# Attention block on one core: where the causal mask of the first chunk's maximum pass is added

## The chip, the core and the metric

The kernel runs on one core of a Trainium2 chip. Five engines work side by side on it, each through its own list of instructions: TensorE (PE in the profile; PEld is its weight load), VectorE (DVE), ScalarE (ACT), GpSimd (POOL) and SyncE (SP), which here only issues DMAs. They wait for one another through semaphores. Matrix products land in PSUM, everything else lives in SBUF. The metric is the device time of the whole program in microseconds (us).

## What is computed

A transformer block on 2048 tokens of width 128, with 16 heads. The part that the change touches is causal attention:

```
Q = (x @ Wq.T).reshape(b, t, h, d)                # 16 heads, d = 8
latent_k = x @ Wk_down.T ; latent_v = x @ Wv_down.T
q_lat  = einsum('bthd,hdl->bthl', Q, q_to_latent)
logits = einsum('bthl,bsl->bhts', q_lat, latent_k) / sqrt(l)
logits = where(tril(ones((t, t))), logits, -1e30)
attn   = softmax(logits, axis=-1)
...
x = layernorm(x + attention(x)) ; x = layernorm(x + ffn(x))
```

The softmax needs the maximum of every row over the keys that the row may see. That maximum is computed in a pass of its own, and only there does a mask have to be *added* to scores; in the second pass the masked probabilities are set to zero.

## The kernel before

The 2048 queries are four chunks of 512 (chunk 0 to 3); a chunk and a head make a unit, 64 in all, in the order chunk by chunk. A unit of chunk c has 4(c+1) tiles. Each unit goes through two passes.

**Maximum pass.** `max_tile(i)` on PE (line 778) multiplies 128 queries with up to 512 keys of one chunk into one of four PSUM banks `s_all` (`S_RING` is 4), as four matmuls of 32 output rows each, which stand in four column groups of the array. The tiles on the diagonal have 128, 256, 384 and 512 keys, and their last 128 columns need the causal mask. In chunk 0 every tile is on the diagonal. There PE adds the mask with four more matmuls (line 798), identity times `mask`, into the bank's last 128 columns, and VectorE takes a plain maximum (`reduce_diagonal`, line 1068). In the chunks 1 to 3 VectorE adds the mask itself while it takes the maximum (line 1072, one instruction that writes `masked_scores` and one that reads the accumulator out to `tile_max`); tiles off the diagonal are reduced in pairs (line 1059). `negate_max(u)` closes a unit, GpSimd splits the result into three bf16 parts (`split_max`, lines 479 to 485), PE turns them (`turn_max`, line 864), and ScalarE copies them as extra rows into `q_aug` (`copy_max`, line 672).

**Second pass.** `score_tile(g)` on PE (line 811) makes the scores less the maximum in one of three banks `t_bank`, ScalarE takes the exponential (line 655), GpSimd zeroes the masked half of the unit's diagonal blocks (`mask_unit`, line 491), and PE multiplies with the values (line 818) into `o_bank`. PE may start a unit's diagonal values only when `mask_unit` is done.

What every engine does in which order is fixed by a slot number g: slot g holds the exponential of tile g, the maximum tiles that are due by then (`S_UP_TO`, 16 tiles ahead in chunk 0), value products six slots behind. The maximum pass of chunk 0's 64 tiles is over when the second pass is at its tile 48 or so. Once, at slot 40, VectorE also quantises the feed-forward weights (lines 1041 to 1050). In chunk 0 GpSimd presets rows of `k_aug` as well (line 462).

PE waits for a free score bank by `s_reduced`, VectorE for a filled one by `s_ready`:

```
if i >= S_RING:
    pe.wait_ge(s_reduced, REDUCED[i - S_RING])
...
dve.wait_ge(s_ready, i + 1)
```

## Time and profile before

| what | us |
|---|---|
| median of 3 runs (480.43 to 480.8) | 480.7 |
| the profiled execution | 479.41 |
| span of its trace | 477.7 |
| PE busy | 436.7 |
| DVE busy | 380.3 |
| ACT busy | 385.1 |
| POOL busy | 185.6 |

The profiled execution's own time is 1.7 us more than the span of its trace, and 1.3 us less than the median of the three runs. Times in the rows are counted from the start of the span. In them an engine's idle time is put down to what ended it ("<- PE" is a wait for PE); a group that is printed as one line with a count, such as "x4", has started at the time shown and is done at that time plus the duration. Matmuls overlap: four of them in four column groups run at once, so that the *start to start* distance, not the duration, tells what a group costs. The first 22 us are loading and projection, chunk 0 fills the span to about 67 us, and from about 460 us the tail runs.

### The profile page before, as it was taken

Reading aid. Unit: us, or ns where it says so; the run is one execution under the profiler, and the core shown is the slowest. Engines: PE = TensorE matmul, PEld = TensorE weight load, DVE = VectorE, ACT = ScalarE, POOL = GpSimd, SP = SyncE. Lnnn points to the kernel's source line nnn. Section 1 sums busy time; section 2 is a strip of 40 time slices with the busy share of each in tenths; the row PEclk is TensorE's granted clock in tenths of the full one; section 3 lists DMA queues with packets and bytes.
Section 4 is the critical chain, followed back from the end, with each engine's and each line's share of the span. In section 5 each row is a group of like instructions: output and inputs, shape, how many; then the busy total and the mean of one; then the engine's idle time right before and its main releaser. Section 6 shows DMA issues by size and latency. Waiting matters only on the chain.

```text
span 477.7 us, 25586 instructions
## 1 busy us (share of the span) xinstructions
PE 436.7 (91%) x10948; PEld 291.6 (61%) x10948; DVE 380.3 (80%) x836; ACT 385.1 (81%) x818; POOL 185.6 (39%) x517
## 2 busy tenths in 40 slices
PE   5499988999999989999999999999999999999971
PEld 1366755766676657566666665666666766767460
DVE  4466897789898898888989898889798998988007
ACT  3178877888988869898888887789898898989952
POOL 6247873666866222363522121124325211112101
PEclk9799999999999999999999999999999999999986
DMA  4482212130312200110100101000100000000000
GB/s 142 132 218 56 54 52 63 28 84 5 75 47 76 53 3 3 25 32 3 55 25 6 51 3 52 5 3 3 52 5 3 26 3 3 4 4 3 3 3 22
DMA packets 10576, 17.75 MB, mean 37 GB/s; under 512 B 1488, under 2 KB 7008, under 8 KB 10464
## 3 DMA queue, kind: packets, MB, share of 16 engines
q1 hardware_dynamic: 9776, 15.10, 11.7%
q8 instruction: 86, 1.41, 1.2%
q0 software_dynamic: 192, 0.52, 0.4%
q10 hardware_dynamic: 496, 0.51, 0.4%
q14 instruction: 26, 0.21, 0.2%
HBM read 11.78 MB, written 4.19 MB: 33 GB/s over the span
## 4 chain that ended last, share of the span: by engine, by line
PE 69%; ACT 12%; DVE 8%; issue 5%; POOL 2%; DMA 2%; SPq 1%; ACTq 1%; DVEq 0%; POOLq 0%
PE t_bank L811 21%; PE o_bank L818 20%; PE s_all L794 20%; ACT probs L655 8%; DVE tile_max L1059 4%; ACT q_aug L672 2%; PE t_bank L765 2%; PE t_bank L872 1%; PE t_bank L874 1%; PE t_bank L864 1%; PE t_bank L894 1%; POOL y L542 1%; DMA q2l_sb<-in_q2lT 1%; PE t_bank L883 1%; PE t_bank L774 1%
## 5 line engine op out<-in xcount | busy, mean ns | idle before, releaser
L655 ACT ACTIVATE probs<-t_bank 128x512 f32<-128x512 f32 (+3 forms) x640 | 317.2, 534 | 54.0 <-PE t_bank L811 38.5
L794 PE MATMUL s_all<-k_aug,q_aug 72*32 72x512 bf16 (+3 forms) x2560 | 239.3, 351 | 12.4 <-DMA k_aug<-k_parts 4.6
L811 PE MATMUL t_bank<-q_aug,k_aug 99*32 99x512 bf16 (+3 forms) x2560 | 245.0, 349 | 4.7 <-ACT q_aug L672 4.2
L1059 DVE TENSOR_REDUCE tile_max<-s_all 128x2 f32<-128x1024 f32 x192 | 228.4, 1218 | 25.5 <-PE s_all L794 23.1
L818 PE MATMUL o_bank<-probs,v_head 128*32 128x128 f32 x4352 | 228.0, 272 | 6.0 <-issue 5.0
L818 PEld LDWEIGHTS o_bank<-probs,v_head 128*32 128x32 f32 x4352 | 142.1, 110 | 60.5 <-issue 8.4
L794 PEld LDWEIGHTS s_all<-k_aug,q_aug 72*32 72x32 bf16 x2560 | 75.8, 96 | 48.4 <-DVE tile_max L1059 26.3
L1072 DVE CUSTOM_DVE_ANT_0 masked_scores<-s_all,mask 128x128 bf16<-128x128 f32 x192 | 86.0, 487 | 18.5 <-PE s_all L794 11.9
L811 PEld LDWEIGHTS t_bank<-q_aug,k_aug 99*32 99x32 bf16 x2560 | 76.8, 94 | 31.5 <-ACT q_aug L672 13.8
L479 POOL CAST max_parts<-neg_max 128x4 bf16<-128x4 f32 x64 | 12.4, 194 | 125.3 <-DVE neg_max L1078 125.2
L491 POOL TENSOR_SCALAR_AFFINE_SELECT probs<-probs 128x512 f32<-128x512 f32 x64 | 40.8, 638 | 45.3 <-ACT probs L655 28.3
L1068 DVE TENSOR_REDUCE tile_max<-s_all 128x1 f32<-128x128 f32 (+1 forms) x64 | 29.2, 484 | 17.5 <-PE s_all L798 16.6
L672 ACT ACTIVATE q_aug<-t_bank 3x512 bf16<-3x512 f32 x64 | 37.6, 587 | 2.6 <-PE t_bank L864 1.0
L525 POOL TENSOR_TENSOR heads_q<-turned,inverse 128x96 f32<-128x96 f32 (+1 forms) x23 | 7.8, 338 | 66.8 <-DVE inverse L1087 66.6
L864 PE MATMUL t_bank<-ident_b,max_parts 128*3 128x128 bf16 x256 | 25.0, 220 | 0.0
L864 PEld LDWEIGHTS t_bank<-ident_b,max_parts 128*3 128x3 bf16 x256 | 17.0, 85 | 9.9 <-issue 1.4
L1087 DVE RECIPROCAL inverse<-turned 128x12 f32<-128x12 f32 (+1 forms) x24 | 5.1, 211 | 21.1 <-ACT turned L668 21.1
L798 PE MATMUL s_all<-mask,ident_b 128*32 128x128 bf16 x256 | 19.0, 232 | 0.4 <-issue 0.4
L471 POOL COPY v_head<-v_all 128x32 f32<-128x32 f32 (+3 forms) x64 | 16.1, 252 | 0.0
L1072 DVE DVE_READ_ACCUMULATOR2_ANT tile_max<- 128x1 f32 x192 | 16.0, 83 | 0.0
L485 POOL TENSOR_TENSOR max_parts<-max_rest,max_parts 128x4 bf16<-128x4 f32 x64 | 13.3, 208 | 5.1
L481 POOL TENSOR_TENSOR max_rest<-neg_max,max_parts 128x4 f32<-128x4 f32 x64 | 13.2, 206 | 5.4
(116 smaller groups left out, 263.5 us busy)
## 6 DMA issues: line engine op xcount, KB each, us to landing
q_aug<-q_parts_dram SPq DMA_DIRECT2D x15, 288.0 KB
k_aug<-k_parts_dram SPq DMA_DIRECT2D x45, 96.0 KB
q_parts_dram<-q_parts SPq DMA_DIRECT2D x10, 128.0 KB, 2.6
k_parts_dram<-k_parts SPq DMA_DIRECT2D x9, 128.0 KB, 3.3
xT_sb<-in_xT SPq DMA_DIRECT2D x3, 256.0 KB, 3.5
out<-z SPq DMA_DIRECT2D x3, 256.0 KB, 4.0
xT_sb<-in_xT ACTq DMA_DIRECT2D x1, 256.0 KB, 3.2
q_parts_dram<-q_parts POOLq DMA_DIRECT2D x2, 128.0 KB, 2.5
```

Of the source, the lines that this page charges most:

```text
L471: pool.tensor_copy(v_head[:, s, 0:n, b * D:(b + 1) * D], v_all[:, 0:n, h * D:(h + 1) * D]).then_inc(v_ready, 1)
L491: pool.affine_select(out=d, in_=d, compare_op=ALU.is_ge, fill=0.0, base=0, pattern=[[0, BC], [1, BT]], channel_multiplier=-1).then_inc(mas ...
L655: act.activation(probs[:, p + o:p + CW], t_bank[BANK_T[g] % T_RING][:, o:CW], ACT.Exp).then_inc(t_exped, 1)
L672: act.activation(q_aug[MAX_ROW:MAXED, u % Q_RING, :], t_bank[BANK_M[u] % T_RING][TURN_ROW:TURN_ROW + PARTS, :], ACT.Copy).then_inc(max_cop ...
L794: mm = pe.matmul(s_bank[i % S_RING][m:m + COL, 0:w], q_aug[0:ROWS, u % Q_RING, r * BT + m:r * BT + m + COL], keys, start=True, stop=c > 0)
L798: mm = pe.matmul(s_bank[i % S_RING][m:m + COL, w - BT:w], ident_b[:, m:m + COL], mask[:, CW - BT:], start=False, stop=True)
L811: mm = pe.matmul(bank[m:m + COL, o:CW], k_aug[0:MAXED, j // BC, h, j % BC * BT + m:j % BC * BT + m + COL], q_aug[0:MAXED, u % Q_RING, o:CW ...
L818: return pe.matmul(to, v_head[:, v_slot(UNITS[u][1]), g - F[u], :], probs[:, p:p + BT], start=start, stop=stop)
L864: mm = pe.matmul(bank[TURN_ROW:TURN_ROW + PARTS, r * BT:(r + 1) * BT], max_parts[:, u % M_RING, r, 0:PARTS], ident_b[:], start=True, stop= ...
L1059: dve.tensor_reduce(tile_max[:, u % M_RING, r:r + 2, cc], scores, AX.X, ALU.max).then_inc(s_reduced, 1)
L1068: dve.tensor_reduce(tile_max[:, u % M_RING, r, c:c + 1], s_bank[i % S_RING][:, 0:w], AX.X, ALU.max).then_inc(s_reduced, 1)
L1072: dve.tensor_tensor_reduce(masked_scores[:, r % 2, 0:w], s_bank[i % S_RING][:, 0:w], mask[:, CW - w:], 1.0, -3.0e38, ALU.add, ALU.max, til ...
```

## The change

The four mask matmuls of every tile of chunk 0 are taken out of `max_tile`, and `reduce_diagonal` takes the branch of the other chunks for chunk 0 too. The wait on `s_reduced` for the tile two before, which guards the two buffers `masked_scores`, is left out for the first two tiles only.

```diff
@@ max_tile
                 for m in range(0, BT, COL):
                     mm = pe.matmul(s_bank[i % S_RING][m:m + COL, 0:w], q_aug[0:ROWS, u % Q_RING, r * BT + m:r * BT + m + COL],
-                                   keys, start=True, stop=c > 0)
-                if c == 0:
-                    for m in range(0, BT, COL):
-                        mm = pe.matmul(s_bank[i % S_RING][m:m + COL, w - BT:w], ident_b[:, m:m + COL], mask[:, CW - BT:],
-                                       start=False, stop=True)
+                                   keys, start=True, stop=True)
                 mm.then_inc(s_ready, 1)
@@ reduce_diagonal
                 dve.wait_ge(s_ready, i + 1)
-                if c == 0:
-                    dve.tensor_reduce(tile_max[:, u % M_RING, r, c:c + 1], s_bank[i % S_RING][:, 0:w], AX.X,
-                                      ALU.max).then_inc(s_reduced, 1)
-                    return
-                dve.wait_ge(s_reduced, REDUCED[i - 2])
+                if i >= 2:
+                    dve.wait_ge(s_reduced, REDUCED[i - 2])
                 dve.tensor_tensor_reduce(masked_scores[:, r % 2, 0:w], s_bank[i % S_RING][:, 0:w], mask[:, CW - w:], 1.0,
                                          -3.0e38, ALU.add, ALU.max, tile_max[:, u % M_RING, r, c:c + 1]).then_inc(s_reduced, 1)
```

On PE, a piece of the steady part of chunk 0, before (line 811 is a score tile of the second pass, 794 a tile of the maximum pass, 798 its mask, 818 values):

```order
L811 MATMUL t_bank<-q_aug,k_aug 32x256 x4
L794 MATMUL s_all<-k_aug,q_aug 32x384 x4
L798 MATMUL s_all<-mask,ident_b 32x128 x4
L811 MATMUL t_bank<-q_aug,k_aug 32x128 x4
L794 MATMUL s_all<-k_aug,q_aug 32x512 x4
L798 MATMUL s_all<-mask,ident_b 32x128 x4
L818 MATMUL o_bank<-probs,v_head 32x128 x4
```

and after, where the lines are numbered four lower (807 is 811, 814 is 818):

```order
L807 MATMUL t_bank<-q_aug,k_aug 32x256 x4
L794 MATMUL s_all<-k_aug,q_aug 32x384 x4
L807 MATMUL t_bank<-q_aug,k_aug 32x128 x4
L794 MATMUL s_all<-k_aug,q_aug 32x512 x4
L814 MATMUL o_bank<-probs,v_head 32x128 x4
```

The row of four mask matmuls behind each tile is gone, and nothing else has changed its place; over the kernel that is 64 such rows.

On VectorE, the end of one unit of chunk 0 and the start of the next, before (1078 is `negate_max`, 1087 an inversion of the softmax sums):

```order
L1068 TENSOR_REDUCE tile_max<-s_all 128x1 [waits s_ready] x3
L1087 RECIPROCAL inverse<-turned 128x12 [waits sums_taken]
L1068 TENSOR_REDUCE tile_max<-s_all 128x1 [waits s_ready]
L1078 TENSOR_REDUCE neg_max<-tile_max 128x4 [waits s_reduced]
L1068 TENSOR_REDUCE tile_max<-s_all 128x1 [waits s_ready] x4
```

and after (1065 is the masked reduction with its read-out, 1080 the inversion, 1071 `negate_max`):

```order
L1065 ISA masked_scores,tile_max<-s_all,mask 128x128 [waits s_reduced,s_ready]
L1065 ISA tile_max 128x1
L1065 ISA masked_scores,tile_max<-s_all,mask 128x256 [waits s_reduced,s_ready]
L1065 ISA tile_max 128x1
L1065 ISA masked_scores,tile_max<-s_all,mask 128x384 [waits s_reduced,s_ready]
L1065 ISA tile_max 128x1
L1080 RECIPROCAL inverse<-turned 128x12 [waits sums_taken]
L1065 ISA masked_scores,tile_max<-s_all,mask 128x512 [waits s_reduced,s_ready]
L1065 ISA tile_max 128x1
L1071 TENSOR_REDUCE neg_max<-tile_max 128x4 [waits s_reduced]
```

Each reduction has become two instructions, and each but the first two waits for a second semaphore. The lists of ScalarE, GpSimd and SyncE are the same before and after.

## Rows read from the trace of the kernel before

**Rows 1.** The page, busy time, share and instructions of each engine.

```profile
PE 436.7 (91%) x10948; PEld 291.6 (61%) x10948; DVE 380.3 (80%) x836; ACT 385.1 (81%) x818; POOL 185.6 (39%) x517
```

**Rows 2.** Windows, a period of three units: length, busy us (count) per engine, clock, DMA.

```profile
49.06:56.88 7.82, 7.63 (x243) 5.54 (x235) 6.00 (x17) 6.94 (x18) 7.13 (x23) 1.00 0.26 68
```

**Rows 3.** Chain of waits, shares by line, of 22:40, then 40:55, then 55:72 us.

```profile
by line: PE t_bank L765 27.5%; PE s_all L794 18.3%; PE t_bank L774 15.0%; PE s_all L798 7.6%; ACT whole L624 6.7%; PE t_bank L811 6.2%; PE o_bank L818 6.1%; issue 5.7%; ACT probs L655 3.1%; ACT q_parts L616 2.9%; PE t_bank L864 2.2%
...
by line: ACT probs L655 35.4%; ACT q_aug L672 18.1%; PE t_bank L811 13.8%; issue 7.1%; PE o_bank L818 7.1%; PE s_all L794 6.5%; PE t_bank L872 5.7%; PE t_bank L864 3.7%; PE t_bank L874 2.6%; PE s_all L798 2.2%; ACTq L654 0.6%
...
by line: ACT probs L655 15.1%; PE s_all L794 11.5%; PE o_bank L818 11.2%; DVE tile_max L1068 10.6%; PE t_bank L811 10.0%; DVE w L1043 6.0%; issue 5.9%; ACT q_aug L672 5.4%; DVE w_t L1047 4.5%; DVE w_t L1042 4.1%; PE s_all L798 3.4%; DVE w_t
```

**Rows 4.** Chain of waits in order of time, around the quantisation: start us, us, what.

```profile
58.10 1.17 DVE tile_max L1068 x2
...
59.45 0.20 DVE tile_max L1068
...
63.87 0.43 DVE tile_max L1068
```

**Rows 5.** Waits in 56.9:68 us: who for whom, us, times, longest.

```profile
PE s_all L794 <- DVE tile_max L1068: 1.6, 1, 1.6
```

**Rows 6.** Waits in 15:85 us, same columns.

```profile
PE s_all L794 <- DMA k_aug<-k_parts_dram: 2.8, 1, 2.8
```

**Rows 7.** Groups, the page: busy us, mean ns, idle before and its releaser.

```profile
L798 PE MATMUL s_all<-mask,ident_b 128*32 128x128 bf16 x256 | 19.0, 232 | 0.4 <-issue 0.4
```

**Rows 8.** Timeline of PE at 51 us: start us, us, engine, line, operation.

```profile
51.03 0.24 PE L794 MATMUL s_all<-k_aug,q_aug 72*32 72x128 bf16 x4
51.09 0.24 PE L798 MATMUL s_all<-mask,ident_b 128*32 128x128 bf16 x4
51.15 0.40 PE L818 MATMUL o_bank<-probs,v_head 128*32 128x128 f32 x8
```

**Rows 9.** Waits in 41:56.9 us, same columns.

```profile
ACT probs L655 <- PE t_bank L811: 1.4, 3, 0.5
```

**Rows 10.** Groups of DVE by shape: busy us, mean ns, idle before and its releaser.

```profile
L1072 DVE CUSTOM_DVE_ANT_0 masked_scores<-s_all,mask 128x512 bf16<-128x512 f32 x48 | 32.7, 682 | 1.0 <-PE s_all L794 0.7
...
L1072 DVE DVE_READ_ACCUMULATOR2_ANT tile_max<- 128x1 f32 x192 | 16.0, 83 | 0.0
L1068 DVE TENSOR_REDUCE tile_max<-s_all 128x1 f32<-128x512 f32 x16 | 10.8, 673 | 0.0
```

**Rows 11.** Timeline of DVE: three plain reductions to `negate_max`, then the masked ones.

```profile
63.87 1.49 DVE L1068 TENSOR_REDUCE tile_max<-s_all 128x1 f32<-128x256 f32 x3
65.39 0.16 DVE L1078 TENSOR_REDUCE neg_max<-tile_max 128x4 f32<-128x4 f32 x1
...
70.04 0.08 DVE L1072 DVE_READ_ACCUMULATOR2_ANT tile_max<- 128x1 f32 x1
70.04 0.42 DVE L1072 CUSTOM_DVE_ANT_0 masked_scores<-s_all,mask 128x256 bf16<-128x256 f32 x1
...
71.59 0.16 DVE L1078 TENSOR_REDUCE neg_max<-tile_max 128x4 f32<-128x8 f32 x1
```

**Rows 12.** Timeline of POOL in chunk 0; in brackets idle time before and its releaser.

```profile
43.38 0.64 POOL L491 TENSOR_SCALAR_AFFINE_SELECT probs<-probs 128x512 f32<-128x512 f32 x1 [0.64 <-ACT probs L655]
...
57.17 0.64 POOL L491 TENSOR_SCALAR_AFFINE_SELECT probs<-probs 128x512 f32<-128x512 f32 x1
...
65.61 0.20 POOL L479 CAST max_parts<-neg_max 128x4 bf16<-128x4 f32 x1 [1.47 <-DVE neg_max L1078]
```

**Rows 13.** Window of POOL alone: length, busy us (instructions), clock, DMA share, GB/s.

```profile
43.38:58.27 14.89, 13.61 (x40) 1.00 0.32 84
```

**Rows 14.** Timeline of PE at 58 us, the values that need that mask.

```profile
58.27 0.39 PE L818 MATMUL o_bank<-probs,v_head 128*32 128x128 f32 x8
```

**Rows 15.** Windows, same columns as rows 2, two stretches before 30 us.

```profile
22.20:25.60 3.40, 3.40 (x56) 1.62 (x48) 1.91 (x6) 0.69 (x2) 0.79 (x4) 0.51 0.80 174
25.60:29.00 3.40, 3.09 (x60) 1.88 (x55) 2.13 (x6) 1.97 (x4) 0.94 (x5) 0.99 0.94 210
```

## The prediction, made before the changed kernel was run

> **What bounds the kernel now.** I read first the busy shares [rows 1]: PE leads with 91%, DVE and ACT stand at 80 and 81%. A saving on PE may therefore count, work moved to DVE may not matter, but these are averages over the whole kernel and the change lies in one stage only: line 798 runs in chunk 0's maximum pass, from 16 to 66 us, and nothing after that differs. So the second view is the window of one period in that stage, 7.82 us for three units [rows 2]: PE busy 7.63, POOL 7.13, ACT 6.94, DVE 6.00. PE is nearly full, POOL and ACT stand close behind it, and only DVE has room (1.82 us in 12 tiles). The third view is the chain of waits of the stage, cut in three pieces [rows 3]: from 22 to 40 us it is nearly all PE (projections, maximum tiles, values); from 40 to 55 us ACT holds more than half of it (exponentials and the copies of the maximum) and PE the rest; from 55 to 72 us it is mixed, with a stretch of DVE from 58.10 to 64.3 us, where the weights are quantised and PE waits 1.6 us for a free score bank [rows 4, 5]. Before 22 us PE waits 2.8 us for unit 1's keys by DMA [rows 6], and what unit 0 saves there is lost in that wait.
>
> **What is removed.** 256 matmuls, 64 groups of four [rows 7]. Their mean of 232 ns is not the price: four run at once and the next group follows closely. In the timeline a group starts at 51.09, after the tile's own at 51.03, and the values behind it start at 51.15 [rows 8]. So a group costs about 0.055 us of PE time at the full clock, and all 64 cost 64 x 0.055 = 3.5 us. That is the upper end of the saving. The likely one is what lies on the chain: 7.6% of 18 us = 1.37 us, 2.2% of 15 us = 0.33 us, 3.4% of 17 us = 0.58 us, together 2.28 us [rows 3].
>
> Does the next engine let that through? From 22 to 40 us PE is alone on the chain, so yes. From 40 to 58 us ACT is the partner: it waits 1.4 us for score tiles in 41 to 56.9 us, in 3 waits of up to 0.5 [rows 9]. Two periods lie there, and the chain's mask share in them is 0.33 us to 55 us and, of the 0.58 us after it, what is left when the four groups behind 64.3 us (4 x 0.06) are taken off, 0.34 us: together 0.67 us, less than these waits hold. The mask matmuls also stand *between* a maximum tile and its `s_ready`; DVE gets each tile one group (0.055 us) sooner.
>
> **What is added.** On DVE 64 plain reductions become 64 masked ones with a read-out. By duration it is 673 ns against 682 ns for 512 columns [rows 10]. The read-out takes 83 ns, but it starts at 70.04 together with the next tile's instruction [rows 11], so it is hidden when a tile follows. Start to start: three plain reductions (256, 384 and 512 columns) from 63.87 to `negate_max` at 65.39 take 1.52 us, the masked ones of the same widths from 70.04 to 71.59 take 1.55 us [rows 11], the exposed last read-out and all waits on the tile two before included. That is 0.01 us a tile; I take 0.015, half as much again, since no tile of 128 columns is among them. 64 x 0.015 = 1 us of DVE in all, of which 12 x 0.015 = 0.2 us a period lies in DVE's 1.82 us of room [rows 2]. Should that room be gone, each tile costs its 0.015. On the chain are only the four tiles around the quantisation [rows 4]: 4 x 0.015 = 0.06 us. The bounds: nothing, if the difference is not there, and the full 0.083 us a tile if every read-out were exposed, which is 4 x 0.083 = 0.33 us on the chain and 1.0 us a period beside it. The added wait on `s_reduced` queues behind it only DVE's own next reductions, and through them `negate_max` and PE's free banks; the tile that it waits for is two back and done by then, as in [rows 11], so I take it at nothing.
>
> The Trainium skill speaks against this, "VectorE: DVE Perf Modes", section "The DRAIN you can't avoid": the next DVE operation does not start until the pipe is empty, so that the count of operations matters and not that of the semaphores. By it the 64 added read-outs would cost their full time, and my sum would come out 0.27 us higher. The trace does not agree for this pair, since the read-out and the next tile both start at 70.04 [rows 11].
>
> **GpSimd, the hidden limit.** POOL waits 0.64 us for ACT before 43.38, and from there on it has no idle time until it waits 1.47 us for DVE at 65.61 [rows 12]: between, one instruction follows the other, busy 13.61 of 14.89 us up to 58.27 with only the short gaps between instructions [rows 13], and its work does not get less. If PE and ACT get faster after 43.38, POOL does not. It gives PE the masked probabilities: the one that ends at 57.17 + 0.64 = 57.81 is needed by the values at 58.27 [rows 12, 14], 0.46 us to spare. What PE gains between 43.38 and 58.27 is the 0.67 us from above, so PE would meet a wait of about 0.2 us there. But it meets it behind the maximum tile that DVE waits for at 58.10, and PE idles 1.6 us for DVE a little later [rows 4, 5]; the wait is hidden by that. In the same way POOL's own 1.47 us of idle time takes up that it falls back.
>
> **The sum**, against the profiled execution of 479.41 us (span 477.7): saved 2.28, given back 0.06, so 2.2 us and **477.2 us** for such an execution. The median of the runs was 1.3 us higher, 480.7, and the work is the same, so the forecast for the median is 480.7 - 2.2 = **478.5 us**, 0.46% less. A measurement of this kernel tells about 0.2%, here 1 us, from no change.
>
> **The rivals.**
>
> *PE counts in full.* Around 36, 39, 48 and 56 us tiles of several kinds interleave in the four column groups, and the chain then credits line 798 with less than it takes. If all 64 groups were on the path, and those of the slow clock more, 3.5 us go: 477.2 us. Against it stand the ACT stretches. Chance 0.13.
>
> *GpSimd and ACT cap it.* If POOL's back-to-back list really ends the wait for all that comes after 43.38, the gain is what came before, 1.37 us, less the 0.06: 1.3 us, 479.4 us. For it speaks the slack of only 0.46 us, against it the 1.6 us of idle PE right behind. Chance 0.12.
>
> *The clock stays low for longer.* From 22.2 to 25.6 us the granted clock is 0.51, that is the lower level of 1.2 GHz, after a stretch in which PE mostly waited for the DMA; in the next 3.4 us it is 0.99, the level of 2.4 GHz, with PE busy 3.09 us [rows 15]. The change takes matmuls out just there. If the second stretch ran at the lower level too, half of these 3.09 us, 1.5 us, would be lost, and 0.7 us remain: 480.0 us, no change by the measurement. Against it: PE has the projections to do there and stays busy without the masks. Chance 0.15.
>
> *VectorE becomes the bound.* In chunk 0 POOL is busy 7.13 of 7.82 us [rows 2], far more than later, where the masked reductions were timed, and DVE would now read `mask` and write `masked_scores` in SBUF beside it. DVE has 1.82 us of room in 12 tiles, 0.15 us a tile; from there on it decides the period. At 0.22 us a tile some 48 tiles of chunk 0 in such periods cost 48 x 0.07 = 3.4 us, which is more than the 2.3 us saved, by 1.1 us: 481.8 us, slower. Against it: the two timed stretches lie at 64 to 72 us [rows 11], where GpSimd is at work as well, and even the fully exposed read-out stays at 0.083. Chance 0.08.
>
> The forecast itself, 2.2 us saved, 1.7 to 2.8 about, has the rest, 0.52.
>
> **How the numbers follow.** Faster by over 0.2% are the forecast, the full count and the cap: 0.52 + 0.13 + 0.12 = 0.77. Within 0.2% is the clock: 0.15. Slower is VectorE: 0.08. The range must leave out no more than 2 in 10: from 476.9 (the full count with a little for the slow clock) to 480.2 (the clock's case with 0.2 to spare) it leaves out VectorE's case and the thin ends.
>
> **What the changed profile would show.** No row of line 798; PE busy less by up to about 3 us and its instructions by 256. The first paired reduction of chunk 1 stands 2.2 us earlier than before if the forecast holds, 1.4 us of it reached by 40 us. The masked reductions in chunk 0 keep 682 ns for 512 columns, and the next tile starts with the read-out. GpSimd still has no idle time from about 42 us on, and a short wait of PE for line 491 at about 56 us may appear. A granted clock near 0.5 beyond 25.6 us would show the clock's case; DVE at over 7.5 us in a period would show VectorE's. The prediction is wrong if the gain made by 67 us is there but not at the end, or if the stretch from 22 to 40 us gets no shorter.

## The result, and the profile after

| | kernel before | changed kernel |
|---|---|---|
| median | 480.75 us (477.91 to 482.20, 8 executions) | 478.05 us (475.99 to 478.58, 8 executions) |
| ratio | | 0.9945, 95% interval 0.9923 to 0.9967 |
| the profiled execution | 479.41 us | 478.03 us |
| span of its trace | 477.7 us | 476.3 us |

The changed kernel is faster by 2.7 us, 0.55%; 478.5 us had been forecast. The two profiled executions, however, lie only 1.4 us apart. Both the 2.7 and the 1.4 have to be explained, and the second turned out to be the harder one.

The page of the changed kernel, its busy line, answers to [rows 1], and its groups of line 1065 (the masked reduction; it is line 1072 of before) to [rows 10]:

```profile
PE 435.6 (91%) x10692; PEld 287.8 (60%) x10692; DVE 381.1 (80%) x900; ACT 384.9 (81%) x818; POOL 185.5 (39%) x517
...
L1065 DVE CUSTOM_DVE_ANT_0 masked_scores<-s_all,mask 128x512 bf16<-128x512 f32 x64 | 43.5, 680 | 1.1 <-PE s_all L794 0.9
L1065 DVE DVE_READ_ACCUMULATOR2_ANT tile_max<- 128x1 f32 x256 | 21.3, 83 | 0.1
```

PE has 256 matmuls less and 1.1 us less busy time, DVE 64 instructions more and 0.8 us more busy time. Of 512 columns there are 64 masked reductions in place of 48, and their mean is 680 ns, so the 16 of chunk 0 cost what the others do. What sets the time is not in these sums. The same period of three units as in [rows 2], second-pass tiles 24 to 36, now reads (length, then busy us and count of PE, PEld, DVE, ACT and POOL, granted clock, DMA share, GB/s; PE's own tile 24 starts 0.7 us ahead of the window in both kernels):

```profile
47.19:54.81 7.62, 7.34 (x192) 4.86 (x186) 6.07 (x29) 6.92 (x18) 7.01 (x21) 1.00 0.25 69
```

It takes 7.62 us where it took 7.82. Twelve mask groups are gone from it, which at the 0.055 us of [rows 8] would be 0.66 us; 0.2 us of that arrived. DVE has 6.07 us of work in place of 6.00 and is far from the end of the period.

Where the gain is made can be read from the starts of the second pass's score tiles in the timelines of PE. Before, for tiles 0, 12, 44, 48 and 64 of the second pass (start us, us, engine, line, operation, in brackets idle time before and its releaser):

```profile
26.74 0.43 PE L811 MATMUL t_bank<-q_aug,k_aug 99*32 99x512 bf16 x3
40.67 0.40 PE L811 MATMUL t_bank<-q_aug,k_aug 99*32 99x512 bf16 x4 [0.48 <-ACT q_aug L672]
60.88 0.40 PE L811 MATMUL t_bank<-q_aug,k_aug 99*32 99x512 bf16 x4
65.91 0.39 PE L811 MATMUL t_bank<-q_aug,k_aug 99*32 99x512 bf16 x4
76.80 0.40 PE L811 MATMUL t_bank<-q_aug,k_aug 99*32 99x512 bf16 x4 [0.40 <-ACT q_aug L672]
```

The same five tiles of the changed kernel:

```profile
26.50 0.43 PE L807 MATMUL t_bank<-q_aug,k_aug 99*32 99x512 bf16 x3
39.12 0.40 PE L807 MATMUL t_bank<-q_aug,k_aug 99*32 99x512 bf16 x4 [0.34 <-ACT q_aug L672]
58.79 0.40 PE L807 MATMUL t_bank<-q_aug,k_aug 99*32 99x512 bf16 x4 [0.25 <-ACT q_aug L672]
63.80 0.54 PE L807 MATMUL t_bank<-q_aug,k_aug 99*32 99x512 bf16 x4
75.99 0.40 PE L807 MATMUL t_bank<-q_aug,k_aug 99*32 99x512 bf16 x4 [0.40 <-ACT q_aug L672]
```

Tile by tile the changed kernel is 0.24, 1.55, 2.09 and 2.11 us ahead, and then, at tile 64, only 0.81 us. So 2.1 us were made by the end of the maximum pass of chunk 0, close to what was forecast, and 1.3 us were lost right behind it. The windows of the changed kernel say how, first the stretch in which the weights are quantised and then the next:

```profile
60.50:63.90 3.40, 1.82 (x52) 1.23 (x55) 3.26 (x13) 1.44 (x5) 2.13 (x6) 1.00 0.00 0
63.90:67.30 3.40, 3.40 (x54) 2.28 (x50) 2.75 (x9) 1.89 (x4) 2.90 (x10) 0.50 0.54 143
```

and of before the same pair:

```profile
62.50:65.90 3.40, 1.81 (x64) 1.35 (x64) 3.26 (x9) 1.50 (x5) 1.84 (x5) 1.00 0.00 0
65.90:69.30 3.40, 3.40 (x95) 2.08 (x88) 3.37 (x7) 2.77 (x7) 2.99 (x10) 1.00 0.43 119
```

In both, PE is busy for little more than half of the first stretch, because it waits for DVE. Behind it the granted clock is 0.50 in the changed kernel's trace, the level of 1.2 GHz, and 1.00 in that of before: 54 matmuls in 3.4 us in place of 95. From tile 64 to the last score tile another 0.4 us went. In that stretch PE stood idle for 0.26 us at 127.8 us for "issue", that is for nothing that the profile shows, between the matmuls of one tile. In the tail 1.0 us came back, since the last score tile starts at 457.84 in place of 458.21 and the end follows 18.5 us behind it in place of 19.5. That gives 2.1 - 1.3 - 0.4 + 1.0 = 1.4 us. Whether the change makes the low clock at 64 us, or it merely fell into this execution, one trace can't tell.

### The profile page after: what moved, and what is told of

Same layout as the page of the kernel before. It is cut to its first block, busy times and chain, and to the rows that moved or that the text cites. A ratio compares the mean times of both kernels' runs of the same rounds, so it can differ in the third digit from the quotient of the medians.

```text
span 476.3 us, 25199 instructions
## 1 busy us (share of the span) xinstructions
PE 435.6 (91%) x10692; PEld 287.8 (60%) x10692; DVE 381.1 (80%) x900; ACT 384.9 (81%) x818; POOL 185.5 (39%) x517
## 4 chain that ended last, share of the span: by engine, by line
PE 70%; ACT 11%; DVE 8%; issue 5%; POOL 2%; DMA 2%; ACTq 1%; SPq 0%; DVEq 0%; POOLq 0%
PE t_bank L807 21%; PE o_bank L814 21%; PE s_all L794 21%; ACT probs L655 8%; DVE tile_max L1055 4%; ACT q_aug L672 2%; PE t_bank L765 2%; PE t_bank L868 1%; PE t_bank L860 1%; PE t_bank L870 1%; DVE masked_scores L1065 1%; PE t_bank L890 1%; DMA q2l_sb<-in_q2lT 1%; POOL y L542 1%; PE t_bank L774 1%
## 5 line engine op out<-in xcount | busy, mean ns | idle before, releaser
L814 PEld LDWEIGHTS o_bank<-probs,v_head 128*32 128x32 f32 x4352 | 143.6, 110 | 60.1 <-issue 8.1
L1065 DVE CUSTOM_DVE_ANT_0 masked_scores<-s_all,mask 128x128 bf16<-128x128 f32 (+3 forms) x256 | 115.2, 487 | 34.1 <-PE s_all L794 26.8
L794 PEld LDWEIGHTS s_all<-k_aug,q_aug 72*32 72x32 bf16 x2560 | 75.1, 96 | 49.1 <-DVE tile_max L1055 26.4
L860 PEld LDWEIGHTS t_bank<-ident_b,max_parts 128*3 128x3 bf16 x256 | 17.4, 85 | 10.8 <-issue 1.8
L1080 DVE RECIPROCAL inverse<-turned 128x12 f32<-128x12 f32 (+1 forms) x24 | 5.1, 212 | 21.1 <-ACT turned L668 21.1
L1065 DVE DVE_READ_ACCUMULATOR2_ANT tile_max<- 128x1 f32 x256 | 21.3, 83 | 0.1
L481 POOL TENSOR_TENSOR max_rest<-neg_max,max_parts 128x4 f32<-128x4 f32 x64 | 13.2, 206 | 5.4
L483 POOL CAST max_parts<-max_rest 128x4 bf16<-128x4 f32 x64 | 12.4, 194 | 4.1
L1071 DVE TENSOR_REDUCE neg_max<-tile_max 128x4 f32<-128x4 f32 (+3 forms) x64 | 10.5, 164 | 2.2
```

What stands on the lines that cost most here:

```text
L481: pool.tensor_tensor(max_rest[:], neg_max[:, m, :], parts[:, :, 0], ALU.subtract).then_inc(done, 1)
L794: mm = pe.matmul(s_bank[i % S_RING][m:m + COL, 0:w], q_aug[0:ROWS, u % Q_RING, r * BT + m:r * BT + m + COL], keys, start=True, stop=True)
L814: return pe.matmul(to, v_head[:, v_slot(UNITS[u][1]), g - F[u], :], probs[:, p:p + BT], start=start, stop=stop)
L860: mm = pe.matmul(bank[TURN_ROW:TURN_ROW + PARTS, r * BT:(r + 1) * BT], max_parts[:, u % M_RING, r, 0:PARTS], ident_b[:], start=True, stop= ...
L1065: dve.tensor_tensor_reduce(masked_scores[:, r % 2, 0:w], s_bank[i % S_RING][:, 0:w], mask[:, CW - w:], 1.0, -3.0e38, ALU.add, ALU.max, til ...
```

## The experiments

Two theories were on the table. By the first (PE's time), the 64 groups cost PE 0.055 us each at most, and those on the path are the gain. By the second (supply), the gain is in the number of instructions: in the trace of before PE twice stood idle for issue in chunk 0, and once the tile in question was a mask matmul. These are all such waits of PE itself in 21 to 75 us there; the changed kernel's trace has none:

```profile
PE s_all L798 <- issue: 0.4, 1, 0.4
PE o_bank L818 <- issue: 0.3, 1, 0.3
```

Beside these, two rivals of the prediction were tried: GpSimd as the cap, and the cost of the masked reduction. The traces are compared in two tables at the end of this section.

**The changed kernel again.** No edit.

> The changed kernel once more, to see whether its executions fall into two groups. Theory A: the gain is made by 64 us (2.1 us earlier than before at the score tile of slot 48), and executions differ by whether a stretch of 3.4 us at the lower clock level falls behind the quantisation of the weights; then executions with a mean granted clock near 0.981 take about 476.5 us, those near 0.976 about 478.1 us, and the median lies between, some 2.2 to 2.7 us under the kernel before. Theory B: the spread has nothing to do with that stretch, and time and granted clock are not related.

Median 476.73 us (475.79 to 477.93, 6 executions), before 479.96 in 23; ratio 0.9938, 0.9915 to 0.9961. The gain repeats. In this trace the clock does not fall behind the quantisation, and tile 64 starts at 75.50: the low clock at 64 us does not always come with the change. The six executions run from 475.79 us at a mean granted clock of 0.979 to 477.93 us at 0.977; they are not in strict order of it, since 477.00 us goes with 0.981.

**PE's part alone.** No mask matmuls, DVE still takes the plain maximum. This kernel leaves out the mask of chunk 0's maximum.

```diff
-                                   keys, start=True, stop=c > 0)
-                if c == 0:
-                    for m in range(0, BT, COL):
-                        mm = pe.matmul(s_bank[i % S_RING][m:m + COL, w - BT:w], ident_b[:, m:m + COL], mask[:, CW - BT:],
-                                       start=False, stop=True)
+                                   keys, start=True, stop=True)
```

> The mask matmuls are taken out and VectorE keeps its plain reduction, so chunk 0's maximum is taken over unmasked scores (the mask of this pass is left out). Theory A (the whole gain is TensorE's): the score tile of slot 48 comes 2.2 us earlier than in the kernel before, within 0.2 us of the changed kernel, and the time is 0.1 us under the changed kernel's to equal. Rival (VectorE's masked reduction costs the full read-out, 0.083 us a tile): slot 48 comes 0.3 us or more ahead of the changed kernel.

Median 477.34 us (12 executions), ratio 0.9946, 0.9926 to 0.9966. The whole gain is there with VectorE's instructions as they were. What the masked reductions cost beside it is too small for the medians. By the traces tile 48 starts 37.1 us behind tile 0, where the three of the changed kernel have 37.3, 37.5 and 37.5, so the expected "within 0.2 us" was met only by the first; the table of the stretch that VectorE holds, below, gives the price. The trace has PE idle for issue once, without any mask matmul in the kernel:

```profile
57.86 0.31 PE L814 MATMUL o_bank<-probs,v_head 128*32 128x128 f32 x3 [0.72 <-issue]
```

It fell in front of the quantisation and cost nothing, since PE then waits 0.3 us for a free bank where it waits 1.6 in the changed kernel.

**VectorE's part alone.** PE adds the mask as before, and DVE adds it a second time, which does not change which keys are masked.

```diff
-                if c == 0:
-                    dve.tensor_reduce(tile_max[:, u % M_RING, r, c:c + 1], s_bank[i % S_RING][:, 0:w], AX.X,
-                                      ALU.max).then_inc(s_reduced, 1)
-                    return
-                dve.wait_ge(s_reduced, REDUCED[i - 2])
+                if i >= 2:
+                    dve.wait_ge(s_reduced, REDUCED[i - 2])
```

> TensorE keeps its mask matmuls and VectorE adds the mask too (twice added, which changes nothing). Theory A: VectorE's part is hidden; slot 48 comes within 0.1 us of the kernel before and the time is the same within 0.2%. Rival: the masked reduction with its read-out is on the path; the time is 0.3 us (four tiles) to 1 us (twelve tiles) longer.

Median 479.59 us (12 executions), ratio 0.9991, 0.9973 to 1.0008. 64 masked reductions with their read-outs and the added wait cost nothing that the medians can tell, and VectorE's case, which needed 0.22 us a tile, is out. The timeline of VectorE in the changed kernel shows the reason: a tile starts with the read-out of the one before. Only the read-out in front of `negate_max` has no tile to hide behind.

```profile
51.08 0.08 DVE L1065 DVE_READ_ACCUMULATOR2_ANT tile_max<- 128x1 f32 x1
51.08 0.69 DVE L1065 CUSTOM_DVE_ANT_0 masked_scores<-s_all,mask 128x512 bf16<-128x512 f32 x1
51.69 0.08 DVE L1065 DVE_READ_ACCUMULATOR2_ANT tile_max<- 128x1 f32 x1
51.81 0.16 DVE L1071 TENSOR_REDUCE neg_max<-tile_max 128x4 f32<-128x4 f32 x1
```

**Twice the mask.** Eight mask matmuls in place of four; adding -1e30 twice masks the same keys.

```diff
-                    for m in range(0, BT, COL):
-                        mm = pe.matmul(s_bank[i % S_RING][m:m + COL, w - BT:w], ident_b[:, m:m + COL], mask[:, CW - BT:],
-                                       start=False, stop=True)
+                    for n in range(2):
+                        for m in range(0, BT, COL):
+                            mm = pe.matmul(s_bank[i % S_RING][m:m + COL, w - BT:w], ident_b[:, m:m + COL], mask[:, CW - BT:],
+                                           start=False, stop=n == 1)
```

> The kernel before with the mask matmuls issued twice per tile, 64 groups more. Theory A (a group costs 0.055 us where TensorE is on the chain): slot 48 comes 2.3 us later than in the kernel before, at most 3.5 us, and the time rises by about that, 2.3 to 3.5 us. Rival (ScalarE and GpSimd set the pace from 43 us on, and TensorE has room there): slot 48 comes only 1.4 us later or less.

Median 482.69 us (6 executions), ratio 1.0069, 1.0044 to 1.0093: 2.7 us slower than before, as much as the change gains in the other direction. By the medians the slope is the same both ways. The trace is of the slowest of the six executions (484.85 us), so its amounts are more than the median's. The waits of PE in 21 to 75 us, and two places of the timeline:

```profile
PE s_all L799 <- issue: 2.3, 4, 1.1
...
PE t_bank L812 <- issue: 0.4, 1, 0.4
```

```profile
45.37 0.29 PE L799 MATMUL s_all<-mask,ident_b 128*32 128x128 bf16 x8 [0.68 <-issue]
...
50.60 0.29 PE L799 MATMUL s_all<-mask,ident_b 128*32 128x128 bf16 x7 [1.05 <-issue]
```

PE stood idle for 2.7 us in chunk 0, four of five times in front of a mask matmul, and waited for nothing that the profile names. Its tile 48 starts 4.8 us later than that of before, beyond the 2.3 to 3.5 us that were expected; about 2 us of the difference are this idle time (2.7 against 0.7 us). The rest is PE's time for the groups and the start, where this execution had 1.7 us more between unit 1's first tile and tile 0, at the lower clock.

**One mask matmul of full width.** The same mask with a fourth of the instructions.

```diff
-                    for m in range(0, BT, COL):
-                        mm = pe.matmul(s_bank[i % S_RING][m:m + COL, w - BT:w], ident_b[:, m:m + COL], mask[:, CW - BT:],
-                                       start=False, stop=True)
+                    mm = pe.matmul(s_bank[i % S_RING][:, w - BT:w], ident_b[:], mask[:, CW - BT:], start=False, stop=True)
```

> The kernel before, with each tile's mask added by one matmul over all 128 output rows instead of four of 32: the same array time (128 columns, 0.055 us), but 64 matmuls and weight loads instead of 256 of each. Theory S (part of the gain is the supply of instructions to TensorE, which ran dry for 0.4 and 0.3 us among the mask matmuls in the profile before): no idle time put down to issue between 30 and 60 us, and the time falls by about half of the gain, 1 to 1.5 us under the kernel before. Theory P (the gain is array time alone): the time is the kernel before's within 0.3 us, or longer, since a matmul over the whole array waits for all four column groups.

Median 487.53 us (6 executions), before 480.18 in 17; ratio 1.0176, 1.0139 to 1.0214. Supply missed: 192 instructions less, no idle time for issue in chunk 0, and still 7.4 us more. PE's time had "or longer" and its reason, but no size. The timeline of PE, from the fastest of the six executions (484.52 us):

```profile
46.84 0.29 PE L794 MATMUL s_all<-k_aug,q_aug 72*32 72x256 bf16 x4
47.07 0.23 PE L797 MATMUL s_all<-mask,ident_b 128*128 128x128 bf16 x1
47.23 0.30 PE L816 MATMUL o_bank<-probs,v_head 128*32 128x128 f32 x2
```

The four narrow ones together took 0.055 us from start to start [rows 8]. The single one stands 0.23 us behind the tile before it, and the next starts 0.16 us behind it. 7.4 us over 64 tiles are 0.115 us each, an average over the kernel. On the chain of waits of 40 to 55 us this line holds 18.3%, where line 798 had 2.2% [rows 3]. The Trainium skill, "TensorE: Matmul & The Clock Gate", section "Part 3: Packing small matmuls — row/col tiling", says that small tiles of the array work at the same time, each on its own output. That a matmul over all 128 columns leaves no group free for a neighbour is an inference from it; the 0.16 us above against 0.055 fit it, and no run here tests it apart. The run does not decide between the two theories, since it brings a cost of its own.

**The kernel before again.** One execution, no edit.

> The kernel before once more, one look. Theory S: TensorE is idle for issue again among matmuls between 28 and 60 us, 0.3 us or more in all, perhaps at other places. Rival (the two idle spells of the first profile were chance): none, and slots 0 to 48 of the second pass take 38.3 to 38.5 us instead of 39.2.

480.45 us. No wait of PE for issue among the mask matmuls, against what supply would have it. From tile 0 to 48 it takes 39.1 us all the same and not the 38.3 to 38.5 expected, since here too the clock falls behind the quantisation:

```profile
60.70:64.10 3.40, 1.81 (x45) 0.95 (x44) 3.16 (x9) 2.39 (x8) 2.96 (x8) 1.00 0.03 5
64.10:67.50 3.40, 3.40 (x62) 2.61 (x66) 2.98 (x8) 0.66 (x2) 1.79 (x7) 0.50 0.02 5
```

So the low stretch at 64 us comes to either kernel. It costs 17.4 us from tile 44 to tile 64 where the trace without it has 15.9.

**GpSimd, tested from the other side.** The nine weight steps that block VectorE at slot 40 are put one by one at the slots 16, 24, ... 80, in the changed kernel and in the one before.

```diff
-    WEIGHTS_AT = 40
+    QUANTISE_AT = {16 + 8 * n: n for n in range(9)}
...
-                if g == WEIGHTS_AT:
-                    quantise_weights()
+                if g in QUANTISE_AT:
+                    quantise_step(QUANTISE_AT[g])
```

The block gives GpSimd and PE a pause in which a lag could be hidden. If the cap is real, the change must gain less without that pause.

> The changed kernel with VectorE's nine weight steps taken one by one at slots 16, 24, ... 80 instead of in one block at slot 40. That takes away the 1.6 us that TensorE idles for a score bank there, and with them the cover for GpSimd. If GpSimd does not hold TensorE: slot 48 comes 1.6 us earlier than in the changed kernel and the time falls by 1.5 us or more, and no stretch at the lower clock level follows at 64 us. If GpSimd's back-to-back list is the next bound: slot 48 comes only 0.5 us earlier or less, and TensorE's values wait for the masked probabilities of units 8 to 11.

> The same spreading in the kernel before. If the block at slot 40 is a cost in itself, this gains as much over the kernel before as its twin gains over the changed kernel, 1.5 us; if GpSimd is the bound once the block is gone, this kernel and its twin come closer together than the 2.6 us between the kernels before and after, to 1.5 us or less, since the changed one runs into GpSimd first.

The changed kernel spread: 474.61 us, ratio 0.9896, 0.9866 to 0.9926 (five executions from 473.63 to 475.89, and one of 2383.85 us, which nothing explains and which the ratio leaves out). Before, spread: 477.32 us (12 executions), ratio 0.9948, 0.9926 to 0.9970. The difference between the two, run side by side, is 2.7 us, as much as with the block; by the scatter of these 17 executions it is between 1.7 and 4.0, over the 1.5 us that a cap would have left. So GpSimd does not cap the change at what chunk 0 gains ahead of 43 us, and that case is out. A wait of PE for GpSimd does come up, once in 56 to 68 us, in the changed and spread kernel:

```profile
63.53 0.43 PE L814 MATMUL o_bank<-probs,v_head 128*32 128x128 f32 x8 [0.16 <-POOL probs L491]
```

It is short, and the difference between the two kernels stays whole. Spreading itself brings 2.9 us before the change. After it, it brings 2.4 to 2.9 us: 5.6 us under the kernel before, less the 2.7 to 3.2 of the change. In the traces 15.9 us from tile 44 to 64 become 14.1, PE is busy for over 3.1 of every 3.4 us from 57 to 67 us in both kernels, and the clock stays at 1.00 there. This version beats both kernels.

**The mask on 16 columns.** The number of matmuls as before, each an eighth as wide; most of the mask is left out.

```diff
-                        mm = pe.matmul(s_bank[i % S_RING][m:m + COL, w - BT:w], ident_b[:, m:m + COL], mask[:, CW - BT:],
-                                       start=False, stop=True)
+                        mm = pe.matmul(s_bank[i % S_RING][m:m + COL, w - BT:w - BT + 16], ident_b[:, m:m + COL],
+                                       mask[:, CW - BT:CW - BT + 16], start=False, stop=True)
```

> The kernel before with its four mask matmuls per tile cut from 128 to 16 columns (so that most of the mask of this pass is left out): the same 256 matmuls and weight loads, an eighth of the array time. Theory P (what the change saves is array time, 0.055 us a group): most of the gain comes, slots 0 to 44 of the second pass take 32.6 us or less against 33.2 before and 32.3 after, and the median lies 1.5 us or more under the kernel before. Theory S (what it saves is instructions that TensorE has to be supplied with): the median stays within 1 us of the kernel before, and idle time for issue shows again in chunk 0.

The two measures disagree. In the trace tile 44 starts 32.6 us behind tile 0, nearly as in the changed kernel (32.3), and there is no idle time for issue in chunk 0, which supply had expected; both speak for PE's time. The median is 479.32 us (12 executions), ratio 0.9992, 0.9973 to 1.0011, as before, which speaks for supply. Its profiled execution (478.10 us) was the fastest of the twelve, and they ran at a mean clock of 0.975, those of the kernel before at 0.977. A line fitted through the executions of both kernels and three of the experiments gives 0.23 us for each 0.001 of mean clock; at equal clock the narrow mask lies 1.0 us below before, where the changed kernel lies 2.3 us below. That is between the two theories. With a scatter of 0.8 us it is no proof of either, the less since the mean clock is itself an outcome of a kernel: it is 0.980 with the mask doubled, the slower kernel.

**GpSimd's presets moved too.** On top of the spread version, eight of the twelve memsets of `k_aug` (line 462) go from chunk 0 to the start of chunk 1.

```diff
-    ONES_AT = {5 + 4 * n: (1 + n // 4, n % 4 * 4) for n in range(12)}
+    ONES_AT = {(5 if n < 4 else 57) + 4 * n: (1 + n // 4, n % 4 * 4) for n in range(12)}
```

> The changed kernel with spread weight steps, and GpSimd's eight presets of k_aug rows for the chunks 2 and 3 moved out of chunk 0, to slots 73 to 101. If GpSimd's back-to-back list is the next bound after the weight steps: the masked probabilities are ready earlier, the spare time of 0.15 us at unit 8 grows to over 0.5 us, and slots 0 to 48 get 0.3 us or more shorter. If ScalarE is the next bound: the spare time grows, but slots 0 to 48 stay at 35.2 us within 0.1 and the time is the same.

Median 476.25 us (8 executions), ratio 0.9924, 0.9900 to 0.9949. The ratios put it 1.3 us above the spread version, the medians of the two separate comparisons 1.6. The spare time between GpSimd's mask and the values at unit 8 grows from 0.15 to 0.58 us, but chunk 0 is no shorter up to tile 44 (32.30 us in both) and 0.14 us shorter from there to tile 64, so GpSimd's presets were hardly in the way; behind it 3.3 us are lost. In 70 to 180 us PE waits for the masked probabilities as follows:

```profile
PE o_bank L814 <- POOL probs L491: 0.8, 2, 0.5
```

Without the move that row reads 0.3 us. That is 0.5 us of the 3.3. Over 70 to 460 us another 1.8 us are idle time for issue in front of maximum tiles, of which the spread version has none; whether that is from the move or chance, one trace can't tell, and the rest stays open:

```profile
PE s_all L794 <- issue: 1.8, 2, 1.3
```

**Each kernel a third time.** One execution each, no edit.

> The kernel before, one more look, to have a third trace of it. From the two traces: slots 0 to 44 take 33.2 us plus whatever is idle for issue (0.68 us in one of two).

> The changed kernel, one more look. From its two traces: slots 0 to 44 take 32.3 us, plus half of whatever part of it lies at the lower clock level, with nothing idle for issue.

Before: 478.56 us, with 0.5 us of idle time for issue in front of a mask matmul and no low clock at 64 us. Changed: 477.58 us, no idle time for issue, low clock from 63.2 us.

**The stretches of the traces**, in us, from the starts of PE's tiles; "issue" is PE's idle time for issue inside chunk 0, "low" a stretch at clock 0.50 behind the quantisation. In the trace of PE's part the idle time moved 1.1 us from the stretch 44 to 64 into that of 12 to 44; up to tile 40 it is level with the changed kernel:

| trace | unit 1 starts | to tile 0 | tile 0 to 12 | 12 to 44 | issue | 44 to 64 | 64 to the last | tail |
|---|---|---|---|---|---|---|---|---|
| before | 21.8 | 5.0 | 13.9 | 20.2 | 0.7 | 15.9 | 381.4 | 19.5 |
| before again | 22.0 | 5.5 | 13.1 | 20.1 | 0 | 17.4, low | 381.3 | 19.5 |
| before, third | 21.5 | 4.8 | 13.5 | 20.1 | 0.5 | 15.9 | 381.3 | 19.5 |
| VectorE's part | 21.2 | 4.9 | 13.2 | 20.1 | 0 | 16.0 | 381.3 | 19.3 |
| PE's part | 21.5 | 5.0 | 12.6 | 20.8 | 0.7 | 14.6 | 381.7 | 18.5 |
| changed | 21.1 | 5.4 | 12.6 | 19.7 | 0 | 17.2, low | 381.9 | 18.5 |
| changed again | 21.4 | 5.5 | 12.9 | 19.7 | 0 | 16.0 | 381.2 | 19.5 |
| changed, third | 21.1 | 5.0 | 12.6 | 19.7 | 0 | 17.2, low | 381.8 | 18.5 |
| narrow mask | 22.0 | 5.0 | 12.7 | 19.8 | 0 | 17.1, low | 381.2 | 18.5 |

**The stretch that VectorE holds.** From [rows 4] on VectorE takes three reductions, the nine weight steps, three reductions and `negate_max`; GpSimd then works towards its mask of unit 11. V is the start of the first of these reductions (58.10 us before), G the end of that mask (67.70 us before). In the changed kernel they are:

```profile
56.06 0.56 DVE L1065 CUSTOM_DVE_ANT_0 masked_scores<-s_all,mask 128x384 bf16<-128x384 f32 x1 [0.18 <-PE s_all L794]
```

```profile
65.09 0.64 POOL L491 TENSOR_SCALAR_AFFINE_SELECT probs<-probs 128x512 f32<-128x512 f32 x1
```

In us, the first column without the idle time for issue, the third without the nine weight steps:

| trace | tile 0 to V | weight steps | V to G, the rest | G to tile 64 |
|---|---|---|---|---|
| before | 30.7 | 4.31 | 5.29 | 9.10 |
| before again | 30.4 | 4.30 | 5.29 | 10.57, low |
| before, third | 30.3 | 4.31 | 5.29 | 9.11 |
| VectorE's part | 30.5 | 4.17 | 5.50 | 9.11 |
| PE's part | 29.5 | 4.16 | 5.29 | 9.11 |
| changed | 29.6 | 4.17 | 5.50 | 10.26, low |
| changed again | 29.8 | 4.15 | 5.50 | 9.12 |
| changed, third | 29.6 | 4.17 | 5.50 | 10.25, low |
| narrow mask | 29.8 | 4.15 | 5.29 | 10.47, low |

PE's mask matmuls count in the first column alone: 0.9 us between the kernels that have them in full and those without. With the narrow mask, as many matmuls of an eighth of the width, 0.7 of the 0.9 us are gone, by one trace. Behind V they make no difference. VectorE's masked reductions count in the third column, 0.21 us. The weight steps differ by up to 0.16 us between traces; that is not the mask's, since VectorE's part alone has 4.17 too.

## Why the prediction was right, and where it was not

**The forecast as a whole.** 2.2 us saved were forecast. Measured were 2.7 us in the first comparison and 3.2 in the second. All executions together, 69 of the kernel before (mean 479.9 us) and 15 of the changed one (477.3), give 2.6 us; at equal clock it is 2.3. Range and side held.

**What bounds the kernel.** Right. The gain is PE's (PE's part alone has all of it), and it is made in chunk 0: at tile 48 the changed kernel is 2.1 us ahead, and behind tile 64 nothing that differs between the traces is work of the change.

**The terms of the chain, 1.37 + 0.33 + 0.58 us.** This step failed, by its terms though not by its total. Take the traces without idle time for issue: from tile 0 to 12 they need 13.1 and 13.2 us with the mask matmuls and 12.6, 12.9 and 12.6 without (12.6 with PE's part alone), 0.5 us less; from 12 to 44 it is 20.1 against 19.7 us, 0.4 us less. So the path gets about 0.9 us shorter up to tile 44, where the shares for the same groups came to 1.37 + 0.67 = 2.0 us. The measure up to VectorE's stretch says the same, 30.3 to 30.7 us against 29.5 to 29.8. "1.4 us of it reached by 40 us" looked right in the first pair of traces (1.55 us at tile 12), but 0.7 of that 1.55 was what before had lost to issue at 34.53 and 38.71, and 0.24 were there at tile 0 already. The third term, 0.58 us, was read off 17 us of which VectorE and GpSimd hold 9.6, from V to G. For the rest this is a reading that no run tests: a share of the chain is the time that a line's instructions cover on it, and when they go, the neighbours that ran beside them in the other column groups are still there and take part of it.

**The four groups behind 64.3 us, 0.24 us.** They gave nothing: the stretch from tile 44 to 64 takes 15.9 us before and 16.0 changed, in the traces at full clock. The table of VectorE's stretch says why. From V to tile 64 nothing depends on PE's mask matmuls: VectorE's list, then GpSimd's, then the values hold the time. At unit 11 of the kernel before, GpSimd's mask and PE's values stand so:

```profile
67.06 0.64 POOL L491 TENSOR_SCALAR_AFFINE_SELECT probs<-probs 128x512 f32<-128x512 f32 x1
```

```profile
67.85 0.31 PE L818 MATMUL o_bank<-probs,v_head 128*32 128x128 f32 x4
```

The mask ends at 67.70, 0.15 us ahead of the values, which is the distance at which PE starts right behind GpSimd (0.15 us also where the spread kernel names the wait, 62.75 + 0.63 to 63.53). It is 0.15 us in all five traces of the table that are at full clock there, with and without the mask matmuls. PE had no room left there; the prediction had looked at unit 8 only.

**What made up for the rest,** 1.4 to 1.7 us between the 0.9 and the measured 2.3 to 2.6, is settled in part, and the total came out right by luck as far as this goes. The ends of the three traces of each kernel lie 1.6 us apart on average: 0.3 us at tile 0, 1.25 from there to tile 44 (0.4 of it idle time for issue), 0.4 lost from 44 to 64 where the changed kernel met the low clock twice and before once, and 0.4 gained behind tile 64, where two of the changed kernel's three tails are the shorter one. The other 1.0 us of the 2.6 lies in executions that have no trace.

Idle time for issue is one share: 0.7, 0 and 0.5 us in three traces of before, 0 in three of the changed kernel, and 2.7 us with the mask doubled. The doubled mask speaks for it that more instructions there cost more such time. But 0.4 us, the mean of three traces, is a thin number, VectorE's part alone and the narrow mask had none with all their mask matmuls, and PE's part alone had 0.7 without any. The start is another candidate: unit 1 begins at 21.1, 21.4, 21.1 and (PE's part) 21.5 us without the mask matmuls and at 21.8, 22.0, 21.5 and (VectorE's part) 21.2 with them, 0.4 us on average. By tile 0 only 0.2 us of that are left. The prediction held that what unit 0 saves is lost in the wait for the DMA [rows 6]; that may be a little wrong, or these are chance. The traces don't decide, and it wasn't tried by itself.

**The cost on VectorE, 0.06 us.** Too small, by less than the medians can tell: with VectorE's part alone the ratio is 0.9991. The traces can tell it. From V to the second `negate_max`, the weight steps taken off, VectorE needs 2.98 or 2.99 us with plain reductions, in five traces of the table, and 3.10 with masked ones, in four; up to the end of GpSimd's mask the difference is 0.21 us. The prediction had taken four of the six tiles, at 0.015 us each where it is 0.02, and had left out the inversion of the softmax sums, which comes later behind masked reductions and for which GpSimd then waits 0.2 us. The Trainium skill, "VectorE: DVE Perf Modes", section "The DRAIN you can't avoid", by which the prediction's sum would have been 0.27 us higher, adds that a next operation which is not held starts earlier. The trace agrees with that for this pair: the read-out and the next tile both start at 51.08 in the changed kernel too.

**The added wait, at nothing.** It is in the same 0.21 us, and what it costs alone was not measured.

**GpSimd.** The meeting at unit 8 came about as forecast. GpSimd and PE in the changed kernel:

```profile
55.37 0.64 POOL L491 TENSOR_SCALAR_AFFINE_SELECT probs<-probs 128x512 f32<-128x512 f32 x1
```

```profile
56.15 0.43 PE L814 MATMUL o_bank<-probs,v_head 128*32 128x128 f32 x8
```

The mask ends at 56.01 and the values start at 56.15, 0.14 us later, where it was 0.46 us before [rows 12, 14], so PE has used up the room. It gained 0.32 us on GpSimd there and not 0.67, and the profile names no wait. PE's wait for a free bank behind it is 1.6 us as before [rows 5], and in the kernels with the weights spread the gain is 2.7 us with nothing to hide behind. The rival, a cap at 1.3 us, is answered. Yet VectorE's block and GpSimd behind it do hold back a part: from tile 0 to 64, without idle time for issue and at full clock, the change brings 0.6 us with the block (49.2 to 48.6) and 1.1 us with the weights spread (47.5 to 46.4).

**The clock.** The rival was that the clock stays low beyond 25.6 us. In the changed kernel's trace it does, until 26.4 us:

```profile
22.90:26.30 3.40, 3.40 (x36) 1.83 (x32) 2.10 (x11) 1.19 (x2) 0.80 (x4) 0.50 0.80 200
26.40:29.80 3.40, 2.98 (x49) 1.43 (x40) 1.36 (x8) 2.46 (x5) 0.94 (x5) 1.00 0.93 252
```

But the kernel before, again, has it low until 26.5 us, so this is where the stretches happen to lie in an execution and not the change. It costs about 0.5 us between unit 1 and tile 0. The place with the greater price, behind the quantisation, was in no rival: 1.2 to 1.5 us, in two of three traces of the changed kernel and in one of three of before. Whether the change makes it likelier is open.

## What to carry to other kernels

When two engines can do a small step, and one is full and the other has almost a quarter of a period free, move it: the added work cost 0.2 us here, in the one stretch where the free engine was itself the bound. Read a matmul's price from start to start, and take even the chain's share of it as an upper end where neighbours run in the same array at the same time: 2.0 us on the chain were 0.9 on the path. Look for stretches that another engine holds from end to end; what PE saves inside one is worth nothing. And do not judge a change of half a per cent by one trace a side, since low clock and idle time for issue move either kernel by more than a microsecond; a block that leaves PE half idle, like the nine weight steps, is worth spreading for that reason too.

## What was not expected of the hardware

- One mask matmul over all 128 columns between others in four column groups cost 0.115 us more than four of 32 columns by the medians, 7.4 us for 64.
- PE can stand idle up to 1.1 us at once without a wait that the profile names: 2.7 us in chunk 0 with the mask doubled, 0 to 0.7 us in the other kernels, by traces of 21 to 75 us.
- Behind a stretch in which PE was busy 1.8 of 3.4 us the granted clock was 0.50 for the next 3.4 us in one execution and 1.00 in another, of the same kernel.
- Where one engine's list holds the stretch, the nine traces of the table agree to 0.01 us even across kernels, 5.29 or 5.50 us from V to G without the weight steps, while whole executions of one kernel differ by over 4 us.
- The tail behind the last score tile takes 19.5 or 18.5 us (18.5 with PE's part alone, with the narrow mask, and in two of three traces of the changed kernel). It is the longer one where a stretch at full clock parts two low ones there. Why the shorter tail should go with one unbroken low stretch is open.
